# Degree products of a graph kernel: float16 counts and weights of 128 columns

## The diff under test

The gathered tiles' counts are kept as float16 in the same place as before, and the row of ones on the moving side is the float16 one. Both kinds of counts get 12 more elements, set to zero in the preparation, so that every fourth element from r up to 512 gives 128 weights in place of 125; the product then writes 128 partitions of its column. The last three are not read. An assertion bounds the counts below 2048, up to which float16 holds every integer.

```diff
+        for t in range(self.TD, T):
+            mine = [self.nodes[q] for q in range(self.NCH) if self.of_tile[q][0] == t]
+            assert all(128 * sum(a <= n < b for a, b in mine) < 2048 for n in range(TN))
...
-        self.CNT = self.INVB[0:1, 2, :]
-        self.DK = tabs[0:T, 2176:2676].bitcast(F16).rearrange("p (b w) -> p b w", b=2)
+        self.CNT = self.INVB[0:1, 2, :].bitcast(F16)[:, 0:512]
+        self.DK = tabs[0:T, 2176:2688].bitcast(F16).rearrange("p (b w) -> p b w", b=2)
...
-N_CONST = 22
+N_CONST = 23
...
+    k.did(e.memset(m.CNT, 0.0))
...
-            e.dma_start(m.DK[:, i % 2, :], m.RA[125:126, at:at + 5, :].rearrange("p a (k q) -> p (a k) q", q=W)
+            e.dma_start(m.DK[:, i % 2, 0:W], m.RA[125:126, at:at + 5, :].rearrange("p a (k q) -> p (a k) q", q=W)
...
-            e.activation(m.CNT, m.bank(7, 0, W, 1), ACT.Copy).then_inc(s["cne"], 1)
+            e.activation(m.CNT[:, 0:W], m.bank(7, 0, W, 1), ACT.Copy).then_inc(s["cne"], 1)
...
-        counts, one = (m.DK[:, t % 2, r:W:R], m.ON16[0:T, 0:1]) if t < c.TD else (m.CNT[:, r:W:R], m.onef[0:1, :])
-        ins = e.matmul(m.bank(4 + c.unit_of["degree", t], r, 1, TN), counts, one, start=True, stop=True)
+        counts, one = (m.DK[:, t % 2, r:512:R], m.ON16[0:T, 0:1]) if t < c.TD else (m.CNT[:, r:512:R], m.ON16[0:1, 0:1])
+        ins = e.matmul(m.bank(4 + c.unit_of["degree", t], r, 1), counts, one, start=True, stop=True)
```

More of the change, by code:

```diff
@@ L753, in __init__ @@
         self.SCOL = tabs[:, 1792:1792 + c.NG * 128]
-        self.CNT = self.INVB[0:1, 2, :]
-        self.DK = tabs[0:T, 2176:2676].bitcast(F16).rearrange("p (b w) -> p b w", b=2)
+        self.CNT = self.INVB[0:1, 2, :].bitcast(F16)[:, 0:512]
+        self.DK = tabs[0:T, 2176:2688].bitcast(F16).rearrange("p (b w) -> p b w", b=2)
         self.ZX = tabs[32:32 + ZROWS, 2176:2176 + RW // 2].bitcast(F16)
-        self.OS = [tabs[:, 2676 + 256 * i:2932 + 256 * i].bitcast(BF16).rearrange("p (s w) -> p s w", s=4)
+        self.OS = [tabs[:, 2688 + 256 * i:2944 + 256 * i].bitcast(BF16).rearrange("p (s w) -> p s w", s=4)
                    for i in range(2)] + [self.FG[:, :].bitcast(BF16).rearrange("p (s w) -> p s w", s=4)]
```

## What the kernel has to compute

```python
src, dst = (edge_index[0], edge_index[1])
cnt = jnp.zeros((node_embedding.shape[0], N_REL), node_embedding.dtype)
cnt = cnt.at[dst, edge_type].add(1.0)
inv_deg = 1.0 / jnp.maximum(cnt[dst, edge_type], 1.0)
X = node_embedding
for l in range(DEPTH):
    # per layer:
    h = jnp.einsum('ni,rio->rno', X, W)
    msg = h[etype, src] * inv_deg[:, None]
    agg = jax.ops.segment_sum(msg, dst, num_segments=X.shape[0])
    out = agg + X @ root + bias
    # layer norm, elu, and X is added
```

## The kernel as it stood

| | |
|---|---|
| median time | 2235.42 us |
| span of the profiled execution | 2232.4 us |
| TensorE busy | 1983.2 us (89%), 16341 instructions |
| weight loads busy | 1275.3 us (57%) |
| VectorE busy | 1560.3 us (70%) |
| ScalarE busy | 824.3 us (37%) |
| GpSimd busy | 1275.2 us (57%) |

### One profiled run, no edit

How to read it: one execution, slowest core, us unless ns; L and a number is a source line. 1 busy time by engine, 2 the same in 40 slices (tenths; PEclk the granted TensorE clock), 3 DMA queues, 4 the chain that set the end, 5 groups by cost and what they waited for, 6 DMA issues and landing times. The chain is left out here.

```text
span 2232.4 us, 46241 instructions
## 1 busy us (share of the span) xinstructions
PE 1983.2 (89%) x16341; PEld 1275.3 (57%) x16341; DVE 1560.3 (70%) x4433; ACT 824.3 (37%) x1679; POOL 1275.2 (57%) x1223
## 2 busy tenths in 40 slices
PE   2587999999999999999999999999999999947991
PEld 1345565566654556565656556665566555637991
DVE  6988788777774567667655766775577677875665
ACT  3676666556564112111111212121022121227991
POOL 2066664565500477777727777772777777752341
PEclk6599999999999999999999999999999999968996
DMA  5256676675744698777669878876887666433336
GB/s 138 66 154 187 200 220 199 188 225 184 210 134 155 215 260 271 254 240 227 201 190 302 260 250 265 265 247 176 264 274 242 195 195 189 141 90 102 95 94 191
DMA packets 211689, 443.95 MB, mean 199 GB/s; under 512 B 40881, under 2 KB 137150, under 8 KB 209795
## 3 DMA queue, kind: packets, MB, share of 16 engines
q1 hardware_dynamic: 138291, 273.04, 38.7%
q0 software_dynamic: 61408, 156.79, 23.7%
q10 hardware_dynamic: 11760, 11.08, 1.9%
HBM read 336.54 MB, written 103.89 MB: 197 GB/s over the span
## 5 line engine op out<-in xcount | busy, mean ns | idle before, releaser
L1447 POOL DMA_INDIRECT n_BIG<-n_xd,n_SIDX x1080 | 1132.1, 1048 | 740.3 <-DMA n_xd<-n_BIG 292.4
L1913 PE MATMUL n_PS<-n_BIG 125*128 125x500 f16 x4800 | 1138.1, 376 | 3.3 <-ACT n_XT L1329 1.9
L1913 PEld LDWEIGHTS n_PS<-n_BIG 125*128 125x128 f16 x4800 | 429.6, 98 | 397.8 <-issue 15.2
L1932 PEld LDWEIGHTS n_PS<-n_OW,n_BIG 128*128 128x128 f16 x4320 | 247.8, 97 | 178.1 <-DMA n_BIG<-n_xd,n_SIDX 52.7
L1932 PE MATMUL n_PS<-n_OW,n_BIG 128*128 128x84 f16 (+21 forms) x4320 | 290.4, 200 | 39.2 <-DMA n_BIG<-n_xd,n_SIDX 35.5
L1952 PE MATMUL n_PS<-n_BIG,n_tabs 128*128 128x256 f16 x2400 | 285.5, 277 | 0.0
L1627 DVE TENSOR_TENSOR n_ST<-n_PS,n_INVB 128x500 f32<-128x500 f32 x200 | 200.4, 1044 | 92.1 <-PE n_PS L1913 52.0
L1952 PEld LDWEIGHTS n_PS<-n_BIG,n_tabs 128*128 128x128 f16 x2400 | 238.6, 99 | 31.8
L1653 DVE SCALAR_TENSOR_TENSOR n_U<-n_PS,n_cw,n_BI 125x256 f32<-125x256 f32 x100 | 48.3, 483 | 236.0 <-PE n_PS L1952 235.7
L1338 ACT ACTIVATE n_tabs<-n_ST 128x1000 f16<-128x1000 f32 x100 | 103.9, 1039 | 294.7 <-DVE n_ST L1627 248.7
L1349 ACT ACTIVATE n_U<-n_U 125x256 f32<-125x256 f32 x100 | 41.4, 414 | 433.5 <-DVE n_U L1663 425.0
(11 more groups left out here) (276 smaller groups left out, 2234.1 us busy)
## 6 DMA issues: line engine op xcount, KB each, us to landing
n_BIG<-n_a SPq DMA_DIRECT2D x175, 625.0 KB
n_a<-n_BIG SPq DMA_DIRECT2D x12, 3125.0 KB, 11.7
n_xg<-n_tabs SPq DMA_DIRECT2D x53, 481.9 KB
n_INVB<-n_ind SPq DMA_DIRECT2D x100, 250.0 KB
n_BIG<-n_xd,n_SIDX POOLq DMA_INDIRECT x1080
n_BIG<-in_L_ffn_W_dram SPq DMA_DIRECT2D x32, 512.0 KB, 4.2
n_xd<-n_BIG SPq DMA_DIRECT2D x75, 112.0 KB
n_whl<-n_BIG SPq DMA_DIRECT2D x16, 512.0 KB
```

The costliest lines, as they stand in the source:

```text
L1447: e.indirect_dma_start(m.GR[:, g % GS, :], None, m.XD[l % 2][:, :], bass.IndirectOffsetOnAxis(ap=m.SIDX[:, i:i + 1], axis=0)).then_inc(s[f ...
L1913: ins = e.matmul(m.bank(2 * p + h, 0, W), m.xps[l % 2][0:TN, part, D * k + 128 * h:D * k + 128 * h + 128], m.RA[0:TN, c.slot_of(n), W * (k ...
L1932: ins = e.matmul(m.bank(2 * p + h, at, c.width[q]), m.GR[:, g % GS, D * part + 128 * h:D * part + 128 * h + 128], ow, start=(first == 0 an ...
```

## A guess before measuring

TensorE's own stream was taken as the bound: 21.2 us from gathered and 3.2 us from near tiles, together 24.4 us, of which 20 to 21 us arrive, giving 2215 us, between 2208 and 2225.

## Measured

Faster: a run takes 0.81% less time than it did.

The changed kernel took 2219.59 us (median of 4 runs, 2216.77 to 2224.56), beside 2234.76 us for the kernel before on the same chip (4 runs, 2233.59 to 2239.89). The ratio is 0.9919, with a 95% interval of 0.9903 to 0.9936; the medians differ by 15.2 us. The profiled execution has a span of 2222.8 us, and is the longest of this kernel's four.

The account below looks back on a forecast made before the run.

Parts of the forecast that it names:

- TensorE's stream bounds this part, and every product is in it: First third of the kernel, counting beside the first layer: TensorE 97% busy, VectorE 82%, all degree products in TensorE's stream.
- Short float16 products: 0.28 us for four, 24.4 us in all: Four degree products fall from 1.91 us (gathered) or 0.55 us (near) to about 0.28 us, 24.4 us off TensorE's stream.
- The near tiles' part of the sum: Degree products of 12 near tiles: 0.55 to 0.28 us for each four, 3.2 us in all.
- The worry that weights at every fourth element would keep their 204 ns: Strided 128-column weight loads might stay at 204 ns; the gathered tiles would then still give 17.7 us.
- 20 to 21 us of it arrive: Of 24.4 us taken off TensorE's stream, 20 to 21 us were likeliest to shorten the whole kernel.
- What gives it back: In the counting, where VectorE's one-hots and the evictions set the rhythm, an earlier product only lengthens a wait.
- Later layers keep the shift: After the counting, later layers follow TensorE's stream and keep the 20 to 21 us gained.
- The way to no gain, 2231 us with all but 4 us turned into waiting,: One-hots, not TensorE, set the pace of counting; all but 4 us becomes waiting, about 2231 us; no separate chance given.

## Review

### Why the prediction was right, and which of its sums was off

The main cause of the 15.2 us (2234.76 to 2219.59 us) is that the four products of a gathered tile hold TensorE's stream for 0.23 us in place of 1.92 us, most of it through the type: with float16 alone, at 125 columns, they held it for 0.56 us and the kernel took 2226.18 us beside 2236.13. With the 128 columns on top it took 2221.14 us in the same set of runs. Of 26.1 us taken off the products some 15 arrived, since TensorE waited longer for other engines and DMAs and ran parts of the rest at the lower clock.

- **TensorE's stream bounds this part, and every product is in it.** Right. With the products of the changed kernel repeated, so that 16.1 us of the stream were taken again, the kernel took 2234.22 us beside 2221.14 us without that, though the eviction, the padding and the buffers were those of the change. The balance is not exact: these products still held 10 us less than before the change, and the kernel was only 1.9 us faster than it (2236.13 us), with a clock of 0.95 between the products in the one execution profiled, the slowest of ten.
- **Short float16 products: 0.28 us for four, 24.4 us in all.** Right in kind, a little small. Loads of 128 columns took 113 to 114 ns (float16 with 125 columns: 204 ns; float32: 318 ns), four products 0.22 to 0.23 us, and the sum is 26.1 us. The 0.28 us came from the recorded length of four short matmuls; for the products the recorded length runs 0.07 us past the start of the next matmul (0.62 and 0.55 us before the change). The near tiles' part of the sum, 4.0 us, was not seen by itself: with 128 columns for them alone the kernel took 2237.72 us beside 2236.13. The worry that weights at every fourth element would keep their 204 ns was not borne out. The Trainium skill, TensorE: Matmul & The Clock Gate, section "Weight-path perf modes — Fast Weight Load (FWL) and DoubleRow", says that the fast load is on when the number of weights is 128 and the type is not FP32, and that its reads may be packed or strided. The trace agrees: 204 ns became 113 ns when the three columns were added, at a step of four elements.
- **20 to 21 us of it arrive.** This step failed in size: 15.2 us arrived, so about 11 us came back where the prediction had left room for 4. The range of 2208 to 2225 us held the time, but the forecast of 2215 us was 4.6 us too low. From the first to the last product the changed kernel took 14.5 us less (569.2 to 554.8 us): its matmuls took 4.7 us more than the shorter products explain, and idle time rose by 6.5 us. A second trace of the same kernel gave 16.2 us, with 7.7 us more idle.
- **What gives it back.** The prediction named VectorE's load, with one-hots, and the evictions as what would turn the gain into waiting. One place is just that: where VectorE works 4 us back to back on other things before it takes the inverse, TensorE's wait for it grew from 1.57 to 3.26 us, by all that the product had given. At the costliest place VectorE was not full: it stood idle for 5.00 us, against 2.15 before, until the inverses had gone to memory and come back. Their store is issued behind that of the node features, and the spread followed the features' store by 14.8 us before and 15.5 us after. TensorE waited 2.31 us for it, where it had not waited before, and the clock then fell to 1.2 GHz for nearly 7 us, in which eight matmuls took 3.54 us in place of 1.85. In total 5.1 us came back there. With the store of the inverses on a queue of its own the store led to the spread in 8.8 us in place of 12.1 and only 0.9 us came back at this place.
- **That queue is not the limit of the whole.** With the same move in both kernels they took 2217.01 and 2231.5 us, so the change was worth 14.5 us again, and idle time between the first and the last product still rose by 8.1 us, in pieces of 2 us and less. In the traces 3.1 us of it are longer waits for ScalarE's evictions of the counts and 2.4 us longer waits for VectorE's inverse; no run took one of them away, so what each is worth in time stays open.
- **Later layers keep the shift.** In the second trace they do: 13.0 us ahead at the last product, 14.4 us at the end (2218.0 against 2232.4 us). In the first, 14.7 us became 9.6 us (2222.8 us), and by windows of 4 us that execution was at the lower clock for some 24 us between 710 and 1700 us, the second for some 10 us and the one before the change for some 14 us. Both lie within the spread of the runs of this kernel, 2216.77 to 2224.56 us.
- **The way to no gain, 2231 us with all but 4 us turned into waiting,** did not happen; well over half arrived.

The Trainium skill, DMA: Bandwidth & Descriptors, section "Two DMAs through the same engine are not ordered", says that within one queue of one DMA engine descriptors start in order but are pipelined. The order fits the traces: the small store, issued 3.3 us behind the large one, needed 12.1 us on the shared queue and 8.8 us on the empty one. That they are pipelined no run here shows.

### What to carry to other kernels

A tiny matmul in the stream of a bound TensorE does not cost what its one column suggests: four of them held it for 1.92 us with float32 weights, 0.55 us with float16 weights of 125 columns and 0.22 us with 128. Look for float32 weights first and then for widths just under 128 (4 us of stream from the width alone did not show in the time), and price them by the start of the next matmul. Some 60% of what was taken off the stream arrived here, where it already waited for its neighbours at a few places: look for the waits that are just covered (here VectorE's 2.15 us for a DMA, with TensorE not waiting), since they open first. A newly opened wait of 2 us can cost twice that when the clock falls behind it.

### What was not expected of the hardware

- 36 float16 products of one column and 128-column weights held the stream for 1.28 us, 36 ns each, though each load is recorded with 113 ns; ten held it for 0.42 us and four for 0.22 us. The recorded length of one load is not what one more of them costs in a row.
- With these rows of tiny products in the stream the granted clock between the first and the last product was 0.95 in that execution, the slowest of its ten, against 0.98 before the change and 0.97 after it.
- The store of one tile's inverses, two DMAs of 1.8 and 0.2 KB, took 9.6 to 12.1 us from its issue to the issue of the DMA that waited for it, where it stood behind a store of node features on the shared queue, and still 8.1 to 8.8 us there on a queue of its own. The next such store took 3.1 to 3.6 us on the shared queue.
